# Transformer tower on one core: h loads and sums issued by ScalarE, routing from the ninth block, gathered rows weighted on ScalarE

## The diff under test

Routing begins two blocks earlier, in the order of the work: X1 falls from 11 to 9, with three extra blocks beside each block under 8 in place of two. `store_acc` and `load_h` move from SyncE's order to ScalarE's, behind the second `head` of each block, so that SyncE's order holds the scatter's loads alone, and later those of the combining. In the third stretch the gather has three buffers, ScalarE multiplies each gathered row by its gate in place (`weigh`, four instructions per block), and VectorE adds with two instructions over 512 elements in place of four multiply-adds over 256. The first loads are also put in another order.

```diff
-    X1 = K // 3
-    XN = 2 * X1
+    X1 = 9
+    XN = 22
     NX = 3
+    AT = (0, 1, 3)
...
-            load_h(sp, 0)
-            load_w(0)
             for dst, src in consts:
...
-            for k in range(XN):
-                if k > 0:
-                    store_acc(sp, k - 1)
-                    if k < XN - 1:
-                        load_h(sp, k + 1)
...
-                elif k >= X1 + 3:
-                    per = -(-(K - NX) // (XN - X1 - 3))
-                    for s in range(NX + per * (k - X1 - 3), min(K, NX + per * (k - X1 - 2))):
-                        load_s(s)
+            for k in range(X1):
...
+            for s in range(K):
+                load_s(s)
...
@@ scalar, first stretch
                     silu(act, k, u)
                     head(act, k, u)
-                    if k < X1 and u < 2:
-                        high_x(2 * k + u)
+                    if u == 1 and k > 0:
+                        store_acc(act, k - 1)
+                        if k < XN - 1:
+                            load_h(act, k + 1)
+                    if NX * k < EXTRA and u in AT:
+                        high_x(NX * k + AT.index(u))
...
@@ scalar, third stretch
+            def weigh(c):
+                q = c % NX
+                act.wait_ge(y_in[q], had_y[q] + rows_of(range(q, c + 1, NX)))
+                for t in range(LT):
+                    for n in range(TOP):
+                        last = act.activation(yg[q][:, t, n, :], yg[q][:, t, n, :], ACT.Copy,
+                                              scale=gates[:, c * LT + t, n:n + 1])
+                last.then_inc(gs_ok, 1)
...
                     silu(act, k, u)
                     head(act, k, u)
+                    if u >= 1 and u - 1 < len(combined(k)):
+                        weigh(combined(k)[u - 1])
+                    if u == 1 and k > XN:
+                        store_acc(act, k - 1)
+                        if k < K - 1:
+                            load_h(act, k + 1)
...
@@ vector, combine
                 for n in range(TOP):
-                    for t in range(LT):
-                        last = dve.scalar_tensor_tensor(out=hc[q][:, t, :], in0=yg[q][:, t, n, :],
-                                                        scalar=gates[:, c * LT + t, n:n + 1], in1=hc[q][:, t, :],
-                                                        op0=ALU.mult, op1=ALU.add)
+                    last = dve.tensor_tensor(hc[q][:], hc[q][:], yg[q][:, :, n, :], ALU.add)
...
@@ gpsimd
-                q = c % 2
-                if c >= 2:
-                    pool.wait_ge(cb_ok, c - 1)
+                q = c % NX
+                if c >= NX:
+                    pool.wait_ge(cb_ok, c - NX + 1)
```

More of the change, by code:

```diff
@@ L1146, in stage_b, with half @@
     held = [len(range(p, EXTRA, NX)) for p in range(NX)]
+    def half(j):
+        return j // NX % 2 if j % NX == 2 else 1 - j // NX % 2
     def norm(dve, k, h, z, done):
@@ L1152, in norm, with load_h, store_acc @@
         last.then_inc(done, 1)
[L1155 to L1160, removed]
+    def load_h(eng, k):
+        eng.dma_start(hb[k % 2][:], hscr[k]).then_inc(hb_in[k % 2], 16)
+    def store_acc(act, k):
+        act.wait_ge(acc_ok, k + 1)
+        act.dma_start(hscr[k], acc[:]).then_inc(acc_out, 16)
     def turn(pe, k):
@@ L1165, in turn @@
             pe.wait_ge(lo_ok3, k)
-            pe.wait_ge(lox_ok, min(2 * k, EXTRA))
-        if k > X1 + 2:
+            pe.wait_ge(lox_ok, min(NX * k - 1, EXTRA))
+        if k > X1 + 1:
             pe.wait_ge(pos_ok, 1)
@@ L1288, in _ @@
             sp.dma_start(raw[1][:, 0:P], a["earlier"]).then_inc(b_load, 16)
-            load_x(0)
-            load_x(1)
+            load_w(0)
+            for j in range(NX):
+                load_x(j)
             keep(0)
-            load_x(2)
+            sp.wait_ge(r_hi, 2)
+            load_w(1)
             load_h(sp, 1)
@@ L1295, in _ @@
             keep_x(1)
-            sp.wait_ge(r_hi, 2)
-            load_w(1)
             load_w(2)
@@ L1302, in _ @@
                 sp.dma_start(zs[n * P:(n + 1) * P, :], zero[:]).then_inc(b_load, 16)
-            for k in range(XN):
-                if k > 0:
-                    store_acc(sp, k - 1)
-                    if k < XN - 1:
-                        load_h(sp, k + 1)
[L1308 to L1325, removed]
-                        load_s(s)
-                elif k >= X1 + 3:
-                    per = -(-(K - NX) // (XN - X1 - 3))
-                    for s in range(NX + per * (k - X1 - 3), min(K, NX + per * (k - X1 - 2))):
-                        load_s(s)
-            store_acc(sp, XN - 1)
+            for k in range(X1):
+                if NX * k < EXTRA:
+                    keep_x(NX * k + 2)
+                if NX * (k + 1) < EXTRA:
+                    load_x(NX * k + 3)
+                if k < X1 - 1:
+                    keep(k + 1)
+                if NX * (k + 1) < EXTRA:
+                    load_x(NX * k + 4)
+                if NS + k < NU:
+                    load_w(NS + k)
+                if NX * (k + 1) < EXTRA:
+                    keep_x(NX * k + 3)
+                    keep_x(NX * k + 4)
+                    load_x(NX * k + 5)
+            sp.wait_ge(tx_ps, EXTRA)
+            sp.wait_ge(zm_out, 16 * X1)
+            for p in range(NX):
+                sp.wait_ge(zx_out[p], 16 * held[p])
+            for s in range(K):
+                load_s(s)
             sp.wait_ge(acc_out, 16 * XN)
@@ L1337, in turn_x @@
                 pe.wait_ge(zx_ok, j + 1)
-                pe.wait_ge(lo_ok3, j // 2 + 1)
+                pe.wait_ge(lo_ok3, j // NX + (2 if j % NX == 2 else 1))
                 if j > 0:
@@ L1359, in logits_x @@
                 pe.wait_ge(lox_ok, j + 1)
-                logits(X1 + j, 1 - j // 2 % 2)
+                logits(X1 + j, half(j))
             def places():
@@ L1365, in places @@
                 pe.wait_ge(th_ok, 2)
-                pe.wait_ge(lo_ok3, X1 + 3)
+                pe.wait_ge(lo_ok3, X1 + 2)
                 pe.matmul(ps[:, 5, :], earlier[:], mask[:, 0:BANK], start=True, stop=True)
@@ L1377, in _ @@
                     hidden(pe, k, u)
+                    if u == 3 and NX * k < EXTRA:
+                        turn_x(NX * k + 2)
                     if u >= 1:
@@ L1381, in _ @@
                         output(pe, k - 1, NS - 1)
[L1382 to L1390, removed]
+                    if u == 0 and k < X1:
+                        logits(k, k % 2)
+                        if k > 0:
+                            logits_x(NX * k - 1)
+                    if NX * k < EXTRA:
+                        if u in (1, 2):
+                            logits_x(NX * k + u - 1)
+                        if u in (0, 1):
+                            turn_x(NX * k + u)
                     if u == 2 and k < XN - 1:
                         turn(pe, k + 1)
-                if k == X1 + 1:
+                if k == X1:
                     places()
@@ L1404, in high_x @@
                 act.wait_ge(tx_ps, j + 1)
-                act.activation(zhi[1 - j // 2 % 2][:].rearrange("p f l -> p (f l)"), ps[:, 6, :], ACT.Copy).then_inc(hix_ok, 1)
-            weights(0)
+                act.activation(zhi[half(j)][:].rearrange("p f l -> p (f l)"), ps[:, 6, :], ACT.Copy).then_inc(hix_ok, 1)
             act.wait_ge(b_load, 16 * (len(consts) + 1))
@@ L1411, in _ @@
             z_high(act, 0)
-            for u in range(1, NS):
-                weights(u)
+            weights(0)
             for k in range(XN):
                 for u in range(NS):
+                    if k == 0 and u < NS - 1:
+                        weights(u + 1)
                     silu(act, k, u)
                     head(act, k, u)
-                    if k < X1 and u < 2:
-                        high_x(2 * k + u)
+                    if u == 1 and k > 0:
[4 more added lines that the diff above has]
+                        high_x(NX * k + AT.index(u))
                     if u == 2 and k < XN - 1:
@@ L1423, in _ @@
                         weights(NS + k)
-                    if k == X1 and u == 0:
+                    if k == X1 - 1 and u == 1:
                         act.wait_ge(lg_ps, K)
@@ L1428, in _ @@
                         act.activation(sc[:, BANK:WIDE], ps[:, 7, 0:NE], ACT.Tanh, scale=0.5).then_inc(th_ok, 1)
+            store_acc(act, XN - 1)
         @block.vector
@@ L1437, in low_x @@
                 dve.wait_ge(hix_ok, j + 1)
-                q = 1 - j // 2 % 2
+                q = half(j)
                 dve.tensor_tensor(zlo[q][:].rearrange("p f l -> p (f l)"), ps[:, 6, :],
@@ L1546, in route @@
             def route(k, u):
+                if (k, u) == (X1 - 1, 2):
+                    keys()
+                if (k, u) == (X1 - 1, 3):
+                    best(0)
+                if (k, u) == (X1, 0):
+                    single(0)
                 if (k, u) == (X1, 1):
-                    keys()
+                    rest()
+                    best(1)
```

(83 more changed lines are left out.)

## What the kernel has to compute

```python
xf = layernorm(h)                                    # 8224 tokens x 256
shared = silu(xf @ shared_w1.T) * (xf @ shared_w2.T) @ shared_w3.T      # hidden 1024
scores = sigmoid(xf @ router_w.T)                    # 8 experts
_, top_idx = top_k(scores + expert_bias, 2)
gates = scores * one_hot(top_idx, 8).sum(-2)
h12 = einsum('td,ehd->teh', xf, w12); h1, h2 = split(h12, 2)
routed = einsum('teh,edh->td', silu(h1) * h2 * gates[:, :, None], w3)
out = h + shared + routed
```

## The kernel as it stood

| what | us |
|---|---|
| time, median of 3 (lowest to highest) | 2676.9 (2669.83 to 2685.94) |
| the profiled execution, its span | 2676.92, 2674.9 |
| PE busy | 2312.7 (86%) |
| DVE, ACT, POOL busy | 1366.2, 1005.2, 709.6 |
| gather issues L1923, 130 of them: busy, idle before | 129.2, 36.8 |
| combine L1876, 128 x 481 ns: busy | 56.2 |

### Its profile

The page is one execution under the profiler, slowest core; times in us unless marked ns, Lnnn a source line. Parts: engine busy times, 40 slices in busy tenths (PEclk is TensorE's granted clock), DMA queues, the critical chain, the costliest instruction groups (busy, mean ns, idle before and its releaser), DMA issues. The chain is left out here.

```text
span 2674.9 us, 44029 instructions
## 1 busy us (share of the span) xinstructions
PE 2312.7 (86%) x15379; PEld 1896.3 (71%) x15380; DVE 1366.2 (51%) x2864; ACT 1005.2 (38%) x2072; POOL 709.6 (27%) x804
## 2 busy tenths in 40 slices
PE   3789999999999999999759999847789999988788
PEld 2566777676767777776539999846667777767778
DVE  5456666666666666665314445622234343435445
ACT  0145445444444454445423333211134444432122
POOL 3233223322332333232011110365500000014454
PEclk9699999999999999999759999967789999988789
DMA  2334332322233333322132331143322222224444
GB/s 70 44 54 73 67 64 54 74 67 59 59 74 67 55 62 73 67 53 48 38 109 103 120 110 60 64 134 116 118 78 84 86 84 86 84 88 140 136 142 140
DMA packets 153298, 221.11 MB, mean 83 GB/s; under 512 B 26290, under 2 KB 97860, under 8 KB 153140
## 3 DMA queue, kind: packets, MB, share of 16 engines
q1 hardware_dynamic: 140340, 184.19, 27.6%
q0 software_dynamic: 12800, 34.75, 4.1%
HBM read 95.16 MB, written 71.14 MB: 62 GB/s over the span
## 5 line engine op out<-in xcount | busy, mean ns | idle before, releaser
L791 DVE TENSOR_REDUCE mx<-ps 128x2 f32<-128x514 f32 x512 | 351.0, 686 | 213.4 <-PE ps L447 213.3
L631 ACT ACTIVATE pT<-ps 128x514 f32<-128x514 f32 x512 | 307.5, 601 | 377.5 <-PE ps L464 374.0
L447 PE MATMUL ps<-km,q 112*128 112x258 f32 x1024 | 264.2, 340 | 90.7 <-DVE mx L791 78.7
L447 PEld LDWEIGHTS ps<-km,q 112*128 112x128 f32 x1024 | 163.2, 192 | 187.2 <-DVE mx L791 139.8
L1189 PE MATMUL ps<-zhi,whi 128*128 128x256 f32 x1056 | 229.8, 299 | 25.0 <-issue 22.0
L1239 DVE TENSOR_TENSOR uu<-ps,sil 128x512 f32<-128x512 f32 x132 | 91.2, 691 | 307.5 <-ACT sil L1212 259.5
L464 PE MATMUL ps<-q,km 114*128 114x258 f32 x1024 | 234.0, 311 | 12.3 <-ACT pT L631 8.6
L1189 PE MATMUL ps<-zlo,whi 128*128 128x256 f32 x1056 | 222.8, 292 | 24.6 <-issue 24.6
L1212 ACT ACTIVATE sil<-ps 128x512 f32<-128x512 f32 x132 | 78.9, 598 | 434.2 <-PE ps L1189 215.3
L1189 PE MATMUL ps<-zhi,wlo 128*128 128x256 f32 x1056 | 224.1, 293 | 13.2 <-issue 12.9
L464 PEld LDWEIGHTS ps<-q,km 114*128 114x128 f32 x1024 | 165.0, 196 | 61.7 <-issue 31.5
(11 more groups left out here) (320 smaller groups left out, 4968.5 us busy)
## 6 DMA issues: line engine op xcount, KB each, us to landing
z<-zs SPq DMA_DIRECT2D x136, 128.0 KB, 2.0
ys<-z SPq DMA_DIRECT2D x136, 128.0 KB, 1.7
q<-qhi SPq DMA_DIRECT2D x128, 129.0 KB, 4.2
km<-khi SPq DMA_DIRECT2D x256, 64.5 KB, 3.4
xs<-in_x SPq DMA_DIRECT2D x64, 256.0 KB, 4.6
raws<-in_wu SPq DMA_DIRECT2D x12, 768.0 KB, 6.0
hscr<-h SPq DMA_DIRECT2D x34, 256.0 KB, 5.1
hb<-hscr SPq DMA_DIRECT2D x33, 256.0 KB
```

Source lines behind the costliest of these rows:

```text
L447: last = pe.matmul(ps[:, k, 0:NP], q2[p % U][0:MAXROW, QAT[g], t * P:(t + 1) * P], km[p % 2][0:MAXROW, k, g, :], start=True, stop=True)
L631: act.activation(pT[:, 2 * g:2 * g + 2, t, :], ps[:, 4:6, 0:N], ACT.Exp, scale=HD ** -0.5).then_inc(s_ok, 1)
L791: dve.tensor_reduce(mx[:, t, 2 * QAT[g]:2 * QAT[g] + 2], ps[:, 0:2, 0:N], AX_X, ALU.max, negate=True).then_inc(mx_ok, 1)
```

## On the chip

Slower: a run takes 1.8% more time than it did.

The change made the kernel slower: 2723.57 us (median of 9 runs, 2712.29 to 2730.49) against 2675.08 us (median of 10 runs of the kernel before, 2666.34 to 2685.94), a ratio of 1.0177 with a 95% interval of 1.0154 to 1.0200. The profiled execution has a span of 2718.9 us against 2674.9 us.

A forecast was written before the change was run, and what follows sets the result against it. SyncE's single order was taken to bound the blocks beside scatter and gather, with TensorE setting the end once loads were free. Gains of about 75 us (first stretch) and about 45 us (third) gave 2557 us, range 2515 to 2615.

The forecast's parts named there:

- SyncE's single order: First stretch, beside scatter and gather: the next h waits behind other loads, with blocks at 33.7 and 25.1 us; gain about 75 us.
- Routing's earlier input: First stretch: routing's input ends some 45 us earlier, so the scatter starts near 1660 instead of 1707 us.
- the scatter's pace: First stretch: with loads free the scatter takes 175 to 190 us and ends near 1845 instead of 1955.
- The price of the new place of h: First stretch: h asked for behind the second head costs 2 to 3 us per block; 14 blocks at 19.5 us.
- The third stretch: Last part, with the gather: eleven blocks at 20 us plus 20 us of start and end make 240; gain about 45 us.
- The strongest other side: Third stretch: ScalarE's ordered waits hold blocks to 31 us, first stretch gains nothing, about 2735 us; chance of slower 0.02.

## Looking back

### Why the prediction was wrong

The prediction was 2557 us, in a range of 2515 to 2615, with 0.95 on faster. The kernel took 2723.57 us against 2675.08 before, a ratio of 1.0177 (1.0154 to 1.0200).

**The main cause.** The scatter (GpSimd's indirect transfers of rows to DRAM), once it runs without a stop, holds TensorE nearly still. In the changed kernel it issued 60 matmuls from 1700 to 1850 us, where the same code does about 430 in 50 us once the scatter is over. With the one addition that GpSimd starts a block's scatter only when the last block's has landed, the changed kernel took 2614.13 us beside 2671.53 us for the kernel before (one run each), and TensorE issued 390 to 408 matmuls in 50 us. With the scatter tied to TensorE's steps it took 2599.87 us beside 2652.32, a ratio of 0.9787 (0.9735 to 0.9838), with 308 to 327 matmuls in 50 us. So with most of the stall gone the change is 2% faster than the kernel before. The stall costs some 4%, by the estimate that the unaltered change takes 1.0177 of the kernel before on those chips too.

**The step that failed.** The prediction named SyncE's single order as the bound of the blocks beside the scatter (33.7 us each, against 16.9 for a plain block), and so held that once the loads were free, TensorE would set the end at its own rate, 19.5 us per block. It put what the scatter itself does to TensorE at nothing. With the loads free TensorE issued 60 matmuls in 150 us, less than half a block of 148. The order of SyncE did cost waits, but those of GpSimd for loads, 6 to 16 us each, also broke the scatter into bursts, and TensorE ran in those pauses and for some ten us beside a burst. The trace of before showed both, in TensorE's waits in 1700 to 1960 us (us in total, times, longest; "issue" stands for idle time that no wait in the profile ends):

```profile
PE ps L1189 <- issue: 38.8, 39, 2.4
PE ps L1171 <- issue: 18.9, 1, 18.9
PE ps L1203 <- issue: 15.0, 23, 1.1
PE ps L1203 <- DVE hlo L1245: 7.1, 4, 3.4
PE ps L1203 <- DVE acc L1253: 4.4, 2, 3.8
```

The one piece of 18.9 us is a late load of h all the same (VectorE waits 21.0 us for it just before), the wait that the prediction had in mind; it came once. The 53.8 us in 62 pieces of at most 2.4 us (first and third row) are not what a late load looks like: they fall beside the bursts of the scatter. The prediction passed over them.

**What held.** Routing's earlier input and the scatter's pace came as forecast: GpSimd's first row of it, at 1707.7 us before, came at 1655.3 (forecast 1660), the blocks took about 180 us (175 to 190) from 1669 us on, and the last ended at 1848 (1845). That the kernel's first stretch ended later all the same is the stall: ten of the sums of its 22 blocks come after 1850 us, the last at 2009.1 in place of 1959.9.

**The price of the new place of h.** Asking for the next h on ScalarE, behind the second `head` of each block, was put at 2 to 3 us per block. That was too high where no transfers disturb it: 431 matmuls in 50 us is 17.2 us per block of 148, against 16.9.

**The third stretch** was to fall from 284 to 240 us and fell to 278.6. The three buffers cut GpSimd's wait for the adds only from 100.1 to 82.5 us. With the gather left out from the fourth block on, the stretch took 223.8 us with blocks of 18.9 us; with it, on the same chip and with only the scatter's loads left out, 261.7 us with blocks of 23.1 us. So 38 us of it are the gather's, and the gate products on ScalarE and the adds cost little. The forecast's 20 us per block came from the fastest 50 us of this stretch before, in which the gather ran too; its other 50 us held 267 to 321 matmuls in place of 368. Part of its price looks like the scatter's: TensorE's idle time without a wait that the profile shows is 19.5 us in this stretch with the gather and 4.9 without it, in the same two runs. By which way the rest comes, and whether stops in the gather would help, was not tested.

**The strongest other side** was told as ScalarE waiting in order for gathers and sums, with blocks of 31 us in the third stretch, at 2735 us. That sum leaves out the 20 us of start and end that the forecast's own has: 11 x 31 + 20 is 361 us, 77 more than 284, and the time about 2754. The measured time came close to 2735 by luck, in another stretch and another way: ScalarE stood because TensorE did.

**What stays open** is the mechanism between the scatter and TensorE. A lack of instructions is out: a loop of 12 matmuls whose instructions were not fetched again did 18 to 25 matmuls in 50 us beside the scatter and 419 after it. The Trainium skill, in "Runtime: NRT & Kernel Launch", section "Instruction fetch mechanics", calls the cost of going on to the next page of instructions mostly hidden; the loop agrees that the fetch is not what binds here. The loads beside the scatter are out: with 30 of 33 left out TensorE did 19 to 30.

Whether it is the transfers or GpSimd's work of issuing them was not separated. Nor is it shown that transfers must land: waiting for them worked, but so did stops of 1.0 to 1.6 us at every second block that waited for TensorE, and of blind pauses only one of 0.5 us was tried (97, 66 and 36 matmuls in 50 us). A mere pile of transfers doesn't fit all rows either: in the kernel before, 30 us into a burst without a stop, TensorE came back from its wait for h and ran for 9 us before it slowed. In "SBUF — State Buffer", section "Who interferes with whom", the Trainium skill says that a DMA never contends with a compute engine; TensorE's 20 matmuls in 50 us beside the scatter show that a plan can't rest on that here, but not where the two meet, at SBUF or elsewhere.

### What to carry to other kernels

A queue's waits can be a throttle that another engine lives on: before removing one, look at what the engines beside it do in the bursts and in the pauses, in windows as short as the bursts. Let a long run of indirect transfers wait for the last few to land: here that made the scatter 50 us longer (230 in place of 180) and still gave back about 4%, by estimate. Read "issue" on an engine that should be busy as a finding, and look at which transfers run beside it.

### What the runs showed of the hardware

- TensorE's pace beside a scatter without stops is most often one matmul in 2.80 us, for unrolled code and for a short loop alike; the other gaps are near 0.70, 1.40, 2.10 or 3.50 us. Late in the scatter some of GpSimd's own issues move from 1.27 to 1.40 us apart (1812.30, 1813.70, 1815.10 us). The profile names no cause for either.
- The effect has a run-up: 16 us after the first transfer in the changed kernel, some 14 us in the run with the loop, some ten us in the bursts of the kernel before. In the first of these TensorE had stood for 19 us, and the 9 us count from its return, not from the first transfer. It ends within some 5 us of the last transfer: from 1780 to 1784 us in the kernel before the DMA share is 0.00 and GpSimd has no row, and TensorE still does only 5 matmuls.
- The rate of transfers doesn't tell: GpSimd issued 42 or 43 instructions in 50 us with TensorE at 308 to 327 matmuls, and 41 to 49 with TensorE at about 20. What told was a stop: 1.5 to 3.4 us at every block, until its transfers had landed (390 to 408 matmuls), or 1.0 to 1.6 us at about every second block (308 to 327). A pause of 0.5 us at every block did not keep TensorE running (97, 66, 36).
